# Weighted value sums of an attention stage: the turned weights become the stationary operand

## The chip, the cores and the metric

One core of one Trainium2 chip. The time is that of one execution of the whole program on the device, in microseconds (us); the profile is of one execution, taken on the chip. The engines by the profile's names: PE is TensorE's matmuls, PEld its loads of stationary operands, DVE is VectorE, ACT is ScalarE, POOL is GpSimd, SP is SyncE (here it only issues DMAs).

## What is computed

A decoder block on x of 4 x 1024 x 256 (fp32): relative-position self-attention with 16 heads of 16 columns, cross-attention over 77 positions, and an 8-expert mixture with a shared expert. The change lies in the self-attention, whose core is, for each of 4 batches and 16 heads:

```python
AC = jnp.einsum('bhid,bhjd->bhij', q + u_bias[None, :, None, :], k)
BD = jnp.einsum('bhid,hjd->bhij', q + v_bias[None, :, None, :], rp)
BD = _rel_shift(BD)
attn = jax.nn.softmax((AC + BD) * scale, axis=-1)
out = jnp.einsum('bhij,bhjd->bhid', attn, v)
```

## The kernel before

The program runs projections, then `build_attention`, then cross-attention and the experts. `build_attention` walks over 64 pairs of head and batch (`m`, called a head below), each with 8 tiles of 128 query rows: 512 tiles (`g`). Each engine has its own hand-written instruction order, a loop over slots `s`; semaphores join them. In one slot PE runs, in this order: the 8 transposes of tile s-10 (line 511: 128x128 exponentials from `sc` into PSUM tile `pp`), the selection product `combine` of tile s-11 (line 519), the products of the positions of tile s (line 469, 3 or 4 pieces, 1152 columns in all, into `pu`) interleaved with the 2 score products of tile s-8 (line 473, 512 columns each, into `pa`), and the weighted values of tile s-10 (line 530). The products of lines 469 and 473 take 48 rows each and lie in two halves of the array's rows.

For the weighted values the stationary operand is `vh`, 128 keys by 32 columns: 16 value columns of the head, a column of ones for the softmax's sum, and zeros. The turned weights `pt` (128 keys by 128 queries) move through it. Key tile j writes partitions 32 (j mod 4) onward of `po`, so four key tiles use four column groups of the array, and two rounds sum in PSUM. The result holds 4 partial sums, turned. ACT copies it to `pb` (`partials`, line 561), and `combine` multiplies the 128x128 `pb` as stationary operand by `sel` (128x17, a table of ones): this adds the four parts and turns the result back, to 17 columns per tile in `po`.
Around it: DVE copies `pp` to `pt` in two halves (`evacuate`, line 580) and adds scores and shifted positions with a running minimum (`total`, line 587). ACT takes exponentials (line 547) and copies the position products out of PSUM into `ub` (`keep_rows`, line 554). SP writes `ub` to a ring in HBM and reads it back skewed, which makes the relative shift. Once per head DVE fills `vh` (`values`), copies 8 finished tiles out of `po` (`take`, line 600) and divides and adds them (`finish`). `pt` has two buffers; `pp` one.

Further on, in the experts' routing, line 1467 turns tiles of tokens and line 1476 multiplies 128x128 fp32 tiles, as stationary operands, by the 8 columns of the router.

Of the kernel before, what the change touches and what calls it, by code (L numbers as in the profile page):

```python
# [4 lines left out]
fp32 = mybir.dt.float32  # L5
ALU = mybir.AluOpType
ACT = mybir.ActivationFunctionType
# [325 lines left out]
def build_attention(nc, t, d):  # L333
# [3 lines left out]
    with ctx:  # L337
        def sb(name, shape, dt):
            return ctx.enter_context(nc.sbuf_tensor(name, shape, dt))

        def sem(name):
            return t.ctx.enter_context(nc.semaphore(name))
# [13 lines left out]
        mn = sb("mn", [P, 4], fp32)  # L356
        rs = sb("rs", [P, TPB], fp32)
        on = sb("on", [P, TPB, VW], fp32)
        vh = sb("vh", [P, TPB, 32], fp32)
        pb = sb("pb", [P, 2, P], fp32)  # L360
        sel = sb("sel", [P, VW], fp32)
        pu = ctx.enter_context(nc.psum_tensor("pu", [P, 3, 512], fp32))
        pa = ctx.enter_context(nc.psum_tensor("pa", [P, L], fp32))
        pp = ctx.enter_context(nc.psum_tensor("pp", [P, 2, 512], fp32))
# [14 lines left out]
        s_pt = sem("s_pt")  # L379
        s_pv = sem("s_pv")  # L380
        s_fin = sem("s_fin")
        s_sel = sem("s_sel")
        s_vh = sem("s_vh")
        s_pb = sem("s_pb")
        s_comb = sem("s_comb")
        s_fs = sem("s_fs")

        ring = d["ring"]
# [2 lines left out]
        LAG = 8  # L391
        READ = 3
        TURN = LAG + 2
        SLOTS = NG + TURN + 2

        def valid(g):

            return 0 <= g < NG
# [6 lines left out]
        with nc.Block() as block:  # L405
            @block.gpsimd
            def _(pool):
                nc.gpsimd.memset(qv[:, :, L:QW].bitcast(fp32), 0.0).then_inc(s_pad, 1)
                nc.gpsimd.memset(vh[:, :, :], 0.0).then_inc(s_pad, 1)

                def load_positions(h):
                    for g, term in enumerate(TERMS):
                        pool.dma_start(rp[g * DH:(g + 1) * DH, h % 2, :].bitcast(fp32),
                                       d["rsplit"][term[1], h * DH:(h + 1) * DH, :]).then_inc(s_rp, 16)

                def load(dst, row, operand, side, m, s):
                    h, b = m // B, m % B
                    for g, term in enumerate(TERMS):
                        pool.dma_start(dst[row + g * DH:row + (g + 1) * DH, m % 2, 0:L].bitcast(fp32),  # L419
                                       d["qsplit"][operand, term[side], h * DH:(h + 1) * DH, b * L:(b + 1) * L]).then_inc(s, 16)  # L420

                load_positions(0)
                load(qv, 0, QV, 0, 0, s_qv)
                load(kk, HALF, KK, 1, 0, s_kq)
                load(qu, HALF, QU, 0, 0, s_kq)
                for m in range(NH - 1):
                    pool.wait_ge(s_u, m * TPB + 1)
                    if m % B == 0 and m // B + 1 < H:
                        load_positions(m // B + 1)
                    load(qv, 0, QV, 0, m + 1, s_qv)  # L430
                    pool.wait_ge(s_ac, m * TPB + 1)
                    load(kk, HALF, KK, 1, m + 1, s_kq)
                    load(qu, HALF, QU, 0, m + 1, s_kq)

            @block.sync
            def _(sp):
                sp.dma_start(sel[:, :], d["sel"]).then_inc(s_sel, 16)

                def write(g):
                    sp.wait_ge(s_ub, g + 1)  # L440
                    if g >= TPB:
                        sp.wait_ge(s_rd[g % 4], (g - TPB) // 4 * 16 + 16)
                    sp.dma_start(ring[g % TPB, :, :], ub[:, g % 4, :]).then_inc(s_wr[g % TPB], 16)

                def read(g):
                    sp.wait_ge(s_wr[g % TPB], (g // TPB + 1) * 16)
                    if g >= 4:
                        sp.wait_ge(s_sc, g - 3)
                    skew = ring[g % TPB, :, :].rearrange("p w -> (p w)")[P - 1:P - 1 + P * (UW - 1)]
                    sp.dma_start(bd[:, g % 4, :],  # L450
                                 skew.rearrange("(p w) -> p w", p=P)[:, 0:L]).then_inc(s_rd[g % 4], 16)

                for s in range(NG + READ):
                    if valid(s):
                        write(s)
                    if valid(s - READ):
                        read(s - READ)

            @block.tensor
            def _(pe):  # L460
                pe.wait_ge(s_pad, 1)
                pe.wait_ge(s_sel, 16)
                pe.wait_ge(t.s_ident, 16)

                def unshifted(m, h, it, edge, a, b):
# [47 lines left out]
                                                       t.ident[:, :])  # L513
                        last.then_inc(s_tr, 1)

                def combine(g):
                    it = g % TPB
                    pe.wait_ge(s_pb, g + 1)
                    nc.tensor.matmul(po[:, P + it * VW:P + (it + 1) * VW], pb[:, g % 2, :], sel[:, :],  # L519
                                     start=True, stop=True).then_inc(s_comb, 1)  # L520

                def weighted(g):
                    pe.wait_ge(s_pt, g * 2 + 2)
                    if g % TPB == 0:
                        pe.wait_ge(s_vh, g // TPB + 1)
                        if g > 0:
                            pe.wait_ge(s_fin, g // TPB)
                    for j in range(TPB):
                        c = 32 * (j % 4)
                        last = nc.tensor.matmul(po[c:c + 32, 0:P], vh[:, j, :], pt[:, g % 2, j * P:(j + 1) * P],  # L530
                                                start=j < 4, stop=j >= 4)
                    last.then_inc(s_pv, 1)

                for s in range(SLOTS):
                    if valid(s - TURN):
                        transposes(s - TURN)
                    if valid(s - TURN - 1):
                        combine(s - TURN - 1)
                    products(s, s - LAG)
                    if valid(s - TURN):  # L540
                        weighted(s - TURN)

            @block.scalar
            def _(act):
                def exponential(g):
                    act.wait_ge(s_sc, g + 1)
                    nc.scalar.activation(sc[:, g % 4, :], sc[:, g % 4, :], ACT.Exp, scale=-1.0,  # L547
                                         bias=mn[:, g % 4:g % 4 + 1]).then_inc(s_exp, 1)

                def keep_rows(g):  # L550
                    act.wait_ge(s_u, g + 1)
                    if g >= 4:
                        act.wait_ge(s_wr[(g - 4) % TPB], ((g - 4) // TPB + 1) * 16)
                    nc.scalar.activation(ub[:, g % 4, :].rearrange("p (c n) -> p c n", c=3),  # L554
                                         pu[:, :, 0:UB], ACT.Copy).then_inc(s_ub, 1)

                def partials(g):
                    act.wait_ge(s_pv, g + 1)
                    if g >= 2:
                        act.wait_ge(s_comb, g - 1)  # L560
                    nc.scalar.activation(pb[:, g % 2, :], po[:, 0:P], ACT.Copy).then_inc(s_pb, 1)  # L561

                for s in range(SLOTS):
                    if valid(s - LAG - 1):
                        exponential(s - LAG - 1)
                    if valid(s):
                        keep_rows(s)
                    if valid(s - TURN):
                        partials(s - TURN)

            @block.vector
            def _(dve):
                dve.wait_ge(s_pad, 2)

                def evacuate(g):
                    for c in range(2):
                        dve.wait_ge(s_tr, g * 2 + c + 1)
# [10 lines left out]
                                                   scale=1.0, scalar=3e38, op0=ALU.add, op1=ALU.min,  # L588
                                                   accum_out=mn[:, g % 4:g % 4 + 1]).then_inc(s_sc, 1)

                def values(m):
                    if m > 0:
                        dve.wait_ge(s_pv, m * TPB)
                    h, b = m // B, m % B
                    nc.vector.tensor_copy(vh[:, :, 0:VW].unsqueeze(2),
                                          t.vx[:, b * TPB:(b + 1) * TPB, h:h + 1, :]).then_inc(s_vh, 1)

                def take(m):
                    dve.wait_ge(s_comb, m * TPB + TPB)
                    nc.vector.tensor_copy(on[:, :, :], po[:, P:P + TPB * VW].rearrange("p (i e) -> p i e", e=VW))\  # L600
                      .then_inc(s_fin, 1)

                def finish(m):
# [10 lines left out]
                for s in range(SLOTS):  # L614
                    done = s - TURN - TPB
                    if done >= 0 and done % TPB == 0:
                        take(done // TPB)
                    if valid(s - TURN):
                        if (s - TURN) % TPB == 0:
                            values((s - TURN) // TPB)  # L620
                        evacuate(s - TURN)
                    if valid(s - LAG):
                        total(s - LAG)
                    if done >= 0 and done % TPB == 0:
                        finish(done // TPB)
# [1300 lines left out]
```

## Time and profile before

| | us |
|---|---|
| median of 3 runs | 2503.1 (2502.68 to 2509.22) |
| the profiled execution | 2504.54 |
| its span in the profile | 2502.7 |
| first transposes of the attention to the last | 167.4 to 1782.3 |

In the span PE is busy 85%, PEld 68%, DVE 75%, ACT 63%, and the mean granted clock of TensorE is 0.921 of full speed. Full speed is 2.4 GHz and the other level is 1.2 GHz, 0.50 in the profile. Shares are averages over stages with different limits, so the attention is read by itself, step by step.

### The profile page before, as it was taken

Reading aid. Unit: us, or ns where it says so; the run is one execution under the profiler, and the core shown is the slowest. Engines: PE = TensorE matmul, PEld = TensorE weight load, DVE = VectorE, ACT = ScalarE, POOL = GpSimd, SP = SyncE. Lnnn points to the kernel's source line nnn. Section 1 sums busy time; section 2 is a strip of 40 time slices with the busy share of each in tenths; the row PEclk is TensorE's granted clock in tenths of the full one; section 3 lists DMA queues with packets and bytes.
Section 4 is the critical chain, followed back from the end, with each engine's and each line's share of the span. In section 5 each row is a group of like instructions: output and inputs, shape, how many; then the busy total and the mean of one; then the engine's idle time right before and its main releaser. Section 6 shows DMA issues by size and latency. Waiting matters only on the chain. (4 is left out here: it accounts for less than half of the span.)

```text
span 2502.7 us, 57145 instructions
## 1 busy us (share of the span) xinstructions
PE 2131.8 (85%) x20980; PEld 1697.0 (68%) x20980; DVE 1874.9 (75%) x3583; ACT 1584.7 (63%) x2307; POOL 499.4 (20%) x820
## 2 busy tenths in 40 slices
PE   6968888888898888888988889898677999788993
PEld 3647767666676666766766766676455777678993
DVE  5538888788887788887887888788886777474564
ACT  2447777677776777777776777677334666434551
POOL 1022121212121121212121112111013000645134
PEclk8969999899998999999998999999888999598996
DMA  7799999999999999999999999999304000315444
GB/s 268 275 304 370 388 372 395 363 380 387 380 373 355 381 392 383 365 395 369 394 380 368 384 377 401 358 388 391 135 1 171 2 0 0 90 58 175 137 159 140
DMA packets 233839, 713.57 MB, mean 285 GB/s; under 512 B 34427, under 2 KB 71791, under 8 KB 232559
## 3 DMA queue, kind: packets, MB, share of 16 engines
q1 hardware_dynamic: 207471, 649.25, 69.1%
q0 software_dynamic: 26112, 60.87, 8.4%
q8 instruction: 165, 2.70, 0.4%
q14 instruction: 91, 0.75, 0.1%
HBM read 345.61 MB, written 364.38 MB: 284 GB/s over the span
## 5 line engine op out<-in xcount | busy, mean ns | idle before, releaser
L554 ACT ACTIVATE ub<-pu 128x1152 f32<-128x1152 f32 x512 | 580.2, 1133 | 417.8 <-DMA ring<-ub 274.9
L587 DVE CUSTOM_DVE_ANT_0 sc<-pa,bd 128x1024 f32<-128x1024 f32 x512 | 626.2, 1223 | 193.0 <-PE pa L473 167.4
L580 DVE COPY pt<-pp 128x512 f32<-128x512 f32 x1024 | 662.7, 685 | 69.1 <-PE pp L511 51.0
L511 PE MATMUL pp<-ident_sb,sc 128*128 128x128 f32 x4096 | 594.8, 291 | 0.9 <-ACT sc L547 0.9
L547 ACT ACTIVATE sc<-sc,mn 128x1024 f32<-128x1024 f32 x512 | 589.0, 1150 | 6.5 <-DVE mn L587 1.2
L511 PEld LDWEIGHTS pp<-ident_sb,sc 128*128 128x128 f32 x4096 | 467.5, 147 | 108.9 <-issue 107.5
L469 PE MATMUL pu<-rp,qv 48*128 48x384 f32 (+2 forms) x1920 | 444.8, 350 | 22.6 <-DMA qv<-qsplit 11.5
L530 PE MATMUL po<-pt,vh 128*32 128x128 f32 x8192 | 344.2, 288 | 98.9 <-DVE pt L580 91.7
L473 PE MATMUL pa<-kk,qu 48*128 48x512 f32 x1024 | 390.1, 462 | 0.0
L530 PEld LDWEIGHTS po<-pt,vh 128*32 128x32 f32 x8192 | 199.6, 112 | 225.6 <-DVE pt L580 196.4
L419 POOL DMA_DIRECT2D kk<-qsplit x192 | 91.9, 484 | 1291.9 <-PE pa L473 1291.5
L469 PEld LDWEIGHTS pu<-rp,qv 48*128 48x128 f32 x1920 | 301.8, 195 | 41.7 <-issue 13.6
L519 PE MATMUL po<-sel,pb 128*128 128x17 f32 x1024 | 185.9, 258 | 98.2 <-ACT pb L561 96.5
L519 PEld LDWEIGHTS po<-sel,pb 128*128 128x128 f32 x1024 | 164.3, 202 | 149.9 <-ACT pb L561 143.2
L473 PEld LDWEIGHTS pa<-kk,qu 48*128 48x128 f32 x1024 | 158.6, 194 | 0.2
L561 ACT ACTIVATE pb<-po 128x128 f32<-128x128 f32 x512 | 139.1, 272 | 24.2 <-PE po L530 22.9
L1109 ACT ACTIVATE ypT<-ypt 77x1024 f32<-77x1024 f32 x64 | 65.3, 1020 | 78.8 <-PE ypt L1033 78.8
L1780 DVE TENSOR_TENSOR xl<-pX,xh 128x256 fp32r<-128x256 f32 x110 | 46.6, 423 | 79.2 <-ACT xh L1602 78.9
L419 POOL DMA_DIRECT2D qv<-qsplit x192 | 91.9, 485 | 9.4 <-issue 9.4
L419 POOL DMA_DIRECT2D qu<-qsplit x192 | 91.9, 485 | 2.0 <-issue 2.0
L1023 PE MATMUL yps<-kbd,qT 128*128 (+1 forms) x256 | 83.2, 450 | 6.3 <-ACT qT L1096 6.2
L1519 PE MATMUL pGU<-wgu_high,xh 128*128 (+1 forms) x220 | 85.4, 388 | 2.5 <-DVE xl L1780 2.4
(209 smaller groups left out, 2697.9 us busy)
## 6 DMA issues: line engine op xcount, KB each, us to landing
ring<-ub SPq DMA_DIRECT2D x512, 576.0 KB, 10.0
bd<-ring SPq DMA_DIRECT2D x512, 512.0 KB, 9.0
qsplit<-parts SPq DMA_DIRECT2D x48, 512.0 KB, 3.9
qv<-qsplit POOLq DMA_DIRECT2D x192, 64.0 KB, 6.7
kk<-qsplit POOLq DMA_DIRECT2D x192, 64.0 KB, 5.4
qu<-qsplit POOLq DMA_DIRECT2D x192, 64.0 KB, 6.2
xsort<-zeros SPq DMA_DIRECT2D x16, 624.0 KB, 6.9
sorted_x<-xsort SPq DMA_DIRECT2D x78, 128.0 KB, 2.1
```

Of the source, the lines that this page charges most:

```text
L419: pool.dma_start(dst[row + g * DH:row + (g + 1) * DH, m % 2, 0:L].bitcast(fp32), d["qsplit"][operand, term[side], h * DH:(h + 1) * DH, b * ...
L469: return nc.tensor.matmul(pu[:, a // UB, a % UB:a % UB + b - a], qv[:, m % 2, row:row + P], rp[:, h % 2, col:col + b - a], start=True, sto ...
L473: return nc.tensor.matmul(pa[:, c * 512:(c + 1) * 512], qu[HALF:HALF + KR, m % 2, it * P:(it + 1) * P], kk[HALF:HALF + KR, m % 2, c * 512: ...
L511: last = nc.tensor.transpose(pp[:, c, j * P:(j + 1) * P], sc[:, g % 4, (4 * c + j) * P:(4 * c + j + 1) * P], t.ident[:, :])
L519: nc.tensor.matmul(po[:, P + it * VW:P + (it + 1) * VW], pb[:, g % 2, :], sel[:, :], start=True, stop=True).then_inc(s_comb, 1)
L530: last = nc.tensor.matmul(po[c:c + 32, 0:P], vh[:, j, :], pt[:, g % 2, j * P:(j + 1) * P], start=j < 4, stop=j >= 4)
L547: nc.scalar.activation(sc[:, g % 4, :], sc[:, g % 4, :], ACT.Exp, scale=-1.0, bias=mn[:, g % 4:g % 4 + 1]).then_inc(s_exp, 1)
L554: nc.scalar.activation(ub[:, g % 4, :].rearrange("p (c n) -> p c n", c=3), pu[:, :, 0:UB], ACT.Copy).then_inc(s_ub, 1)
L561: nc.scalar.activation(pb[:, g % 2, :], po[:, 0:P], ACT.Copy).then_inc(s_pb, 1)
L580: nc.vector.tensor_copy(pt[:, g % 2, c * 512:(c + 1) * 512], pp[:, c, :]).then_inc(s_pt, 1)
L587: nc.vector.tensor_tensor_reduce(out=sc[:, g % 4, :], in0=pa[:, :], in1=bd[:, g % 4, :], scale=1.0, scalar=3e38, op0=ALU.add, op1=ALU.min, ...
L1519: last = nc.tensor.matmul(gu_ps[:, s % 2, 0:2 * F], x_parts[a][:, s % 2, c, :], w, start=n == 0, stop=n == KC * 3 - 1)
```

## The change

`vh`, `pb`, `sel`, `partials`, `combine` and `values` go, with their semaphores. In `weighted` the 128x128 turned weights are the stationary operand, the 17 value columns of the head move (read from `t.vx` in place), and the 8 key tiles sum in PSUM into 17 columns of `po`. Each half of `pt` is waited for by itself, and `take` waits for the weighted matmuls in place of `combine`. The slot loop is one slot shorter.

```diff
-        SLOTS = NG + TURN + 2
+        SLOTS = NG + TURN + 1
...
-                sp.dma_start(sel[:, :], d["sel"]).then_inc(s_sel, 16)
...
-                def combine(g):
-                    it = g % TPB
-                    pe.wait_ge(s_pb, g + 1)
-                    nc.tensor.matmul(po[:, P + it * VW:P + (it + 1) * VW], pb[:, g % 2, :], sel[:, :],
-                                     start=True, stop=True).then_inc(s_comb, 1)
-
                 def weighted(g):
-                    pe.wait_ge(s_pt, g * 2 + 2)
-                    if g % TPB == 0:
-                        pe.wait_ge(s_vh, g // TPB + 1)
-                        if g > 0:
-                            pe.wait_ge(s_fin, g // TPB)
+                    m, h, b, it = place_of(g)
+                    if it == 0 and m > 0:
+                        pe.wait_ge(s_fin, m)
                     for j in range(TPB):
-                        c = 32 * (j % 4)
-                        last = nc.tensor.matmul(po[c:c + 32, 0:P], vh[:, j, :], pt[:, g % 2, j * P:(j + 1) * P],
-                                                start=j < 4, stop=j >= 4)
+                        if j % 4 == 0:
+                            pe.wait_ge(s_pt, g * 2 + j // 4 + 1)
+                        last = nc.tensor.matmul(po[:, it * VW:(it + 1) * VW], pt[:, g % 2, j * P:(j + 1) * P],
+                                                t.vx[:, b * TPB + j, h, :], start=j == 0, stop=j == TPB - 1)
                     last.then_inc(s_pv, 1)
...
                     if valid(s - TURN):
                         transposes(s - TURN)
-                    if valid(s - TURN - 1):
-                        combine(s - TURN - 1)
                     products(s, s - LAG)
                     if valid(s - TURN):
                         weighted(s - TURN)
...
-                def partials(g):
-                    act.wait_ge(s_pv, g + 1)
-                    if g >= 2:
-                        act.wait_ge(s_comb, g - 1)
-                    nc.scalar.activation(pb[:, g % 2, :], po[:, 0:P], ACT.Copy).then_inc(s_pb, 1)
...
-                def values(m):
-                    if m > 0:
-                        dve.wait_ge(s_pv, m * TPB)
-                    h, b = m // B, m % B
-                    nc.vector.tensor_copy(vh[:, :, 0:VW].unsqueeze(2),
-                                          t.vx[:, b * TPB:(b + 1) * TPB, h:h + 1, :]).then_inc(s_vh, 1)
-
                 def take(m):
-                    dve.wait_ge(s_comb, m * TPB + TPB)
-                    nc.vector.tensor_copy(on[:, :, :], po[:, P:P + TPB * VW].rearrange("p (i e) -> p i e", e=VW))\
+                    dve.wait_ge(s_pv, m * TPB + TPB)
+                    nc.vector.tensor_copy(on[:, :, :], po[:, 0:TPB * VW].rearrange("p (i e) -> p i e", e=VW))\
                       .then_inc(s_fin, 1)
```

## Rows read from the trace of the kernel before

**Rows 1.** The page's slices: 40 equal parts of the span, in tenths.
```profile
PEclk8969999899998999999998999999888999598996
DMA  7799999999999999999999999999304000315444
```

**Rows 2.** Stretch, busy (count) PE, PEld, DVE, ACT, POOL, clock, DMA, GB/s.
```profile
200.00:1850.00 1650.00, 1435.26 (x16062) 1127.33 (x16059) 1360.09 (x2438) 1185.92 (x1511) 291.16 (x598) 0.94 0.98 362
```

**Rows 3.** Groups by line: busy us, mean ns | idle before them, releaser.
```profile
L580 DVE COPY pt<-pp 128x512 f32<-128x512 f32 x1024 | 662.7, 685 | 69.1 <-PE pp L511 51.0
L587 DVE CUSTOM_DVE_ANT_0 sc<-pa,bd 128x1024 f32<-128x1024 f32 x512 | 626.2, 1223 | 193.0 <-PE pa L473 167.4
L547 ACT ACTIVATE sc<-sc,mn 128x1024 f32<-128x1024 f32 x512 | 589.0, 1150 | 6.5 <-DVE mn L587 1.2
L554 ACT ACTIVATE ub<-pu 128x1152 f32<-128x1152 f32 x512 | 580.2, 1133 | 417.8 <-DMA ring<-ub 274.9
...
L1476 PEld LDWEIGHTS pH<-zwr,zturned 128*128 128x128 f32 x128 | 29.2, 334 | 0.0
```

**Rows 4.** Tile pp: loads, duration ns min/median/max, first to last start.
```profile
L511 PEld LDWEIGHTS pp<-ident_sb,sc x4096: 137/141/232, 167.4 to 1782.3; 128*128 128x128 f32 x196
```

**Rows 5.** Loads of one slot at clock 1.0, in time: start us, us.
```profile
1003.20 0.86 PEld L511 LDWEIGHTS pp<-ident_sb,sc 128*128 128x128 f32 x8 [0.20 <-issue]
1004.28 0.30 PEld L519 LDWEIGHTS po<-sel,pb 128*128 128x128 f32 x2 [0.23 <-ACT pb L561]
1004.61 0.18 PEld L469 LDWEIGHTS pu<-rp,qv 48*128 48x128 f32 x1
...
1005.39 0.38 PEld L530 LDWEIGHTS po<-pt,vh 128*32 128x32 f32 x16 [0.26 <-DVE pt L580]
1005.96 0.31 PEld L511 LDWEIGHTS pp<-ident_sb,sc 128*128 128x128 f32 x3 [0.20 <-issue]
```

**Rows 6.** Loads of two slots at clock 0.50 (three pieces, then four).
```profile
765.30 0.29 PEld L469 LDWEIGHTS pu<-rp,qv 48*128 48x128 f32 x1
...
766.56 0.63 PEld L530 LDWEIGHTS po<-pt,vh 128*32 128x32 f32 x16 [0.44 <-issue]
...
767.57 1.57 PEld L511 LDWEIGHTS pp<-ident_sb,sc 128*128 128x128 f32 x8 [0.38 <-issue]
...
769.12 0.55 PEld L519 LDWEIGHTS po<-sel,pb 128*128 128x128 f32 x2
...
769.71 0.29 PEld L469 LDWEIGHTS pu<-rp,qv 48*128 48x128 f32 x1
...
771.07 0.63 PEld L530 LDWEIGHTS po<-pt,vh 128*32 128x32 f32 x16 [0.22 <-issue]
...
772.08 1.57 PEld L511 LDWEIGHTS pp<-ident_sb,sc 128*128 128x128 f32 x8 [0.38 <-issue]
```

**Rows 7.** The router's loads for one pair of tiles in order of time.
```profile
2155.17 1.83 PEld L1476 LDWEIGHTS pH<-zwr,zturned 128*128 128x128 f32 x8
```

**Rows 8.** The router's stretch and the one after it; columns as rows 2.
```profile
2152.00:2188.00 36.00, 35.95 (x177) 35.98 (x177) 16.66 (x14) 15.52 (x29) 32.74 (x30) 0.50 0.34 102
...
2198.00:2240.00 42.00, 40.08 (x274) 37.26 (x273) 35.81 (x104) 16.45 (x51) 18.30 (x19) 1.00 0.15 54
```

**Rows 9.** The attention's start and first dip in clock; columns as rows 2.
```profile
133.00:167.00 34.00, 13.91 (x42) 9.68 (x42) 1.88 (x3) 12.23 (x11) 12.31 (x27) 0.50 0.86 250
167.00:173.50 6.50, 6.07 (x39) 4.89 (x39) 4.04 (x8) 4.78 (x6) 1.15 (x3) 0.50 0.97 323
173.50:224.00 50.50, 45.21 (x557) 36.18 (x559) 44.93 (x80) 40.27 (x52) 8.57 (x18) 1.00 1.03 386
224.00:235.00 11.00, 11.00 (x91) 9.19 (x83) 7.07 (x12) 6.99 (x9) 0.00 (x0) 0.54 1.03 413
```

**Rows 10.** Waits on line 519: who for whom, us in total, times, longest.
```profile
DVE on L600 <- PE po L519: 51.3, 64, 1.5
```

More of the change, by code:

```diff
@@ L358, in build_attention @@
         on = sb("on", [P, TPB, VW], fp32)
-        vh = sb("vh", [P, TPB, 32], fp32)
-        pb = sb("pb", [P, 2, P], fp32)
-        sel = sb("sel", [P, VW], fp32)
         pu = ctx.enter_context(nc.psum_tensor("pu", [P, 3, 512], fp32))
@@ L381, in build_attention @@
         s_fin = sem("s_fin")
[L382 to L385, printed above, removed]
         s_fs = sem("s_fs")
@@ L408, in _ @@
                 nc.gpsimd.memset(qv[:, :, L:QW].bitcast(fp32), 0.0).then_inc(s_pad, 1)
-                nc.gpsimd.memset(vh[:, :, :], 0.0).then_inc(s_pad, 1)
                 def load_positions(h):
@@ L461, in _ @@
                 pe.wait_ge(s_pad, 1)
-                pe.wait_ge(s_sel, 16)
                 pe.wait_ge(t.s_ident, 16)
@@ L567, in _ @@
                         keep_rows(s)
-                    if valid(s - TURN):
-                        partials(s - TURN)
             @block.vector
             def _(dve):
-                dve.wait_ge(s_pad, 2)
                 def evacuate(g):
@@ L618, in _ @@
                     if valid(s - TURN):
-                        if (s - TURN) % TPB == 0:
-                            values((s - TURN) // TPB)
                         evacuate(s - TURN)
```

## The prediction

> **What bounds the kernel now.** I read the page's slices first, then the attention by stretches, the groups by line, and single slots in order of time. Between slices 5 and 28 the DMA engines are busy in nine tenths or more of each slice and the granted clock lies mostly at nine tenths [rows 1]; from 200 to 1850 us the DMA share is 0.98 and the clock 0.94 [rows 2]. The attention is 512 tiles. The last of the eight loads of a tile's transposes starts 0.7 us after the first (0.86 less 0.14), so 511 steps lie between 167.4 and 1782.3 - 0.7 = 1781.6 us [rows 4, 5]: 1614.2 / 511 = 3.159 us per step.
>
> One undisturbed slot at clock 1.0 takes 2.76 us (1003.20 to 1005.96) [rows 5]. DVE's work in it is two copies of 0.685 and one sum of 1.223, 2.59 us; ACT's two large ones are 1.150 and 1.133 [rows 3]. PE, DVE and DMA are thus near each other. The other 0.4 us of the mean step are of two kinds: waits on full DMA queues (ACT's copies of line 554 waited 274.9 us for the ring's writes [rows 3]), and stretches at the low clock such as 224 to 235 us, in which PE was busy all 11.00 us at clock 0.54 [rows 9]. A PE-bound slot at the low clock took 772.08 - 767.57 = 4.51 us [rows 6].
>
> **The change, part by part.**
>
> *Weighted values.* Sixteen loads of 32 columns in four column groups become sixteen loads of full 128x128 fp32 tiles, and instead of 128 columns 17 move after each. PE's time is then set by the loads. The nearest rows are the router's, which have the same shape: 128x128 fp32 stationary, 8 columns moving. Eight of those loads take 1.83 us from first start to last end, one is 0.334 [rows 3, 7]: (1.83 - 0.33) / 7 = 0.214 us from load to load, at clock 0.50 [rows 8]. At clock 1.0 half of that, 0.107; the transposes' eight full loads in 0.86 us agree with it (0.86 / 8 = 0.108) [rows 5]. So the weighted values cost 16 x 0.107 = 1.71 us per tile at the high clock and 16 x 0.214 = 3.42 at the low one. They cost now 0.57 (1005.39 to 1005.96) and 1.01 (771.07 to 772.08), turn to the next shape included [rows 5, 6]. If the 17 columns (0.03 us at the low clock) did not hide behind the next load, 3.42 would become 3.9; the router's 8 columns hid, so I keep 3.42.
>
> *Combine, partial copies, selection table, value copies.* Combine's stretch on PE, 0.33 us at the high clock (1004.28 to 1004.61) and 0.59 at the low one, is cut [rows 5, 6]. ACT's copy for it is cut too, but ACT, with 2.28 us of other work, is not what a longer PE step waits for. One small DMA and a once-per-head copy on DVE go; I cost them at nothing, since a longer PE step covers DVE.
>
> *Waits.* Weighted values now wait for each half of `pt` by itself. Transposes and products come before them on PE, and at the low clock the first four transposes are followed by about 2.3 us of PE work, more than a copy of 0.685 [rows 3]; I cost this wait at nothing. `take` waits for the last weighted matmul instead of combine; queued behind it on DVE are the next two `pt` copies, which cannot start before the next transposes anyway. It waited 51.3 us in 64 times before [rows 10], and that goes. The weighted values of a head's first tile wait for `take`; transposes and products of about 3 us stand ahead of it, so no cost.
>
> *The sum at the high clock.* From transposes to products 1.41 us now, less two combine loads (0.21) and a wait of 0.23: 0.97, and up to 1.2 if the turn of shapes costs more; I take 1.02, near the lower end because that wait is in the row. Products 0.78 now with a wait of 0.26 inside: 0.55 to 0.78, I take 0.70 [rows 5]. With 1.71 the step is 3.43 (3.2 to 3.7).
>
> *The sum at the low clock.* Transposes to products 769.71 - 767.57 = 2.14 now; less two combine loads at 0.214 it is 1.71; but the last transposed tile moves 128 columns after its load, where combine moved 17, and 128 columns take as long as a load: + 0.18, so 1.89 (ends 1.71 and 2.14). Products 1.36 with four pieces and 766.56 - 765.30 = 1.26 with three, which is one slot in four: 1.335 [rows 6]. With 3.42 the step is 6.645 (6.47 to 6.9).
>
> **Which clock.** This decides. The attention's first slots find the clock at 0.50 (133 to 167 us, PE mostly idle), and it rose at 173.5 us, after 6.5 us of full slots as they are now, packed weighted values among them [rows 9]. In later dips it came back in the same way, after a few slots with PE busy throughout (the one of 224 to 235 us stands for them) [rows 9]. The router's stretch is the other example: from 2152 to 2188 us PE and its loads were busy 35.95 and 35.98 of 36 us, a mix of transposes and narrow matmuls behind full loads, and the clock stayed at 0.50 throughout; when the narrow matmuls had ended and wide ones ran, it stood at 1.00 [rows 8]. In the changed slot half of the time at the low clock (3.42 of 6.645) is of the router's kind, and the wide packed matmuls that stood there are gone. PE is busy in both examples, so busy alone does not raise the clock. I therefore expect that the clock is low when the attention begins and does not rise until it ends.
>
> The Trainium skill speaks the other way ("TensorE: Matmul & The Clock Gate", section "Part 1: The HAM clock gate"): the throttled state is the default and sustained PE activity releases it. By that rule the changed PE, which hardly idles, would get the high clock, which is the first rival below with its time; the trace disagrees in the router's stretch [rows 8].
>
> **The forecast.** 511 steps of 6.645 are 3395.6 us; from 167.4 the last tile's transposes start at 3563.0. What follows took 2502.7 - 1781.6 = 721.1; the last tile's weighted values add about 2, and the last ten slots, without position products, save about 5. The span is 4281 us. The profiled execution was 1.84 longer than its span, and 1.4 over the median of three runs; 4283 us. The bounds of the turns give 4194 (6.47) and 4413 (6.9). DMA has no say: the same bytes in twice the time halve a share of 0.98.
>
> **The rivals.**
>
> 1. *The clock is high throughout.* PE never idles in the changed slot, and that is enough. Step 3.43, so 167.4 + 511 x 3.43 + 721 + 2 = 2643 us (2530 to 2780). At 3.43 us the DMA demand is 3.159 / 3.43 of now, and the waits for the ring go. Against it: the router's rows and the low clock at the start. 0.09.
>
> 2. *The clock swings.* It rises at times, when the transposes and products of a slot stand close, and falls at a head's boundary. Each ten slots at the high clock save 32 us. A third of them gives 3750, two thirds 3200; few swings give 4000 to 4180. Between 2780 and 4190 us, more of it at the upper end, since each rise has to come out of the low state. 0.12, of it 0.05 over 3850.
>
> 3. *Loads keep their high-clock price at the low clock.* With the 0.107 that the slot at 1.0 shows [rows 5], the low step is 6.645 - 16 x 0.107 = 4.93 and the time 3410. The router's 0.214 at clock 0.50 contradicts it [rows 3, 7, 8]. 0.01. The Trainium skill ("TensorE: Matmul & The Clock Gate", section "LDWEIGHTS (loading the stationary operand)") gives a load's time as its columns divided by 1.2 GHz, 107 ns for 128; this trace agrees at the high clock and not at the low one.
>
> 4. *Not slower.* The attention is bound by DMA at 3.159 us per step, and PE's added work fits into that. For this a full load with 17 columns would have to cost at most (3.159 - 1.02 - 0.70) / 16 = 0.09 us at the high clock, and the clock would have to be high. At 0.06 the PE step is 2.7, DMA is left as the bound, and a quieter head boundary could give back some 0.1 us per step: about 2450. For it: loads overlap matmuls, and the next load can start early. Against it: every row with full fp32 loads shows 0.107 or 0.214. 0.03.
>
> **How the numbers follow.** The forecast itself, 4190 to 4410, has 0.75. With the 0.05 of swings above 3850 it makes 0.80; the range is 3850 to 4410. What a measurement of this kernel can tell from no change is about 0.3%, 7.5 us. Slower by more than that: the forecast and the first three rivals, 0.97; the fourth is mostly faster, 0.02, and 0.01 within 0.3%.
>
> **What would show it.** Right: the clock row of the page at five tenths from the attention's start to its end, loads of line 519's successor, the `pt` loads, 0.21 us apart, 16 per tile, no wait of PE on `pt`, DVE and ACT idle for half of each step, a DMA share near 0.5, slots of 6.6 us. Wrong on the clock: `pt` loads 0.11 us apart and slots of 3.4 us. Wrong on the loads: spacing below 0.09 us at clock 1.0, or the waits for the ring still there. Wrong on the turns: slots of 6.4 or 6.9 us at clock 0.50 with loads at 0.21.

## The result

The changed kernel takes 4283.1 us (median of 4 runs, 4280.6 to 4284.7) against 2505.3 before (median of 4): a ratio of 1.709, 95% interval 1.706 to 1.712. The profiled execution took 4284.72, its span 4282.9.

The page's slices of the changed kernel, as [rows 1]:

```profile
PEclk9655555555555555555555555555555557897898
DMA  7766666666666666666666666666666640201344
```

The granted clock stands at five tenths through the attention, and the DMA engines are no longer busy all the time. Two stretches of 200 to 3550 us, as [rows 2]:

```profile
200.00:1850.00 1650.00, 1650.00 (x7403) 1482.27 (x7401) 682.21 (x1120) 555.71 (x498) 144.39 (x303) 0.50 0.62 182
1850.00:3550.00 1700.00, 1700.00 (x7602) 1524.53 (x7602) 702.39 (x1154) 562.70 (x505) 140.11 (x294) 0.50 0.61 177
```

PE is busy in every microsecond of them, at 0.50, where it was busy 1435 of 1650 us at 0.94 before. DVE and ACT do in 3350 us about what they did in half of that. Tile `pp` again, as [rows 4], and the groups of line 512 (the weighted values) and of the two copies beside it, as [rows 3]:

```profile
L500 PEld LDWEIGHTS pp<-ident_sb,sc x4096: 182/230/371, 166.2 to 3554.4; 128*128 128x128 f32 x196
```
```profile
L512 PEld LDWEIGHTS po<-vx,pt 128*128 128x128 f32 x8192 | 1784.7, 330 | 178.2 <-issue 137.7
...
L550 DVE COPY pt<-pp 128x512 f32<-128x512 f32 x1024 | 708.0, 691 | 1594.1 <-PE pp L500 1594.1
L534 ACT ACTIVATE ub<-pu 128x1152 f32<-128x1152 f32 x512 | 578.9, 1131 | 2227.7 <-PE pu L458 2227.7
```

The transposes run from 166.2 to 3554.4 us, where they ended at 1782.3. ACT's copy of the position products, which waited 274.9 us for the ring's writes [rows 3], now waits 2227.7 for PE. One slot, loads in order of time, as [rows 6] (the row of two more loads of line 458 is left out):

```profile
2003.48 1.76 PEld L500 LDWEIGHTS pp<-ident_sb,sc 128*128 128x128 f32 x8
2005.56 0.28 PEld L458 LDWEIGHTS pu<-rp,qv 48*128 48x128 f32 x1 [0.33 <-issue]
...
2006.82 3.48 PEld L512 LDWEIGHTS po<-vx,pt 128*128 128x128 f32 x16
2010.04 1.76 PEld L500 LDWEIGHTS pp<-ident_sb,sc 128*128 128x128 f32 x8
```

From transposes to transposes 6.56 us: 2.08 to the products, 1.26 to the weighted values, 3.22 to the next transposes. This slot has four pieces of position products; the slots of three pieces take the same three stretches, and most of those of four take 0.1 more for the products. The mean step is (3552.9 - 166.2) / 511 = 6.63 us, 3552.9 being the first load of the last transposes. The sixteen loads span 3.48 us, the last of them 0.333 long: 0.21 from load to load.

### The profile page after: what moved, and what is told of

Its sections match the earlier page's. It is cut to its first block and busy times, and to the rows that moved or that the text cites. A ratio compares the mean times of both kernels' runs of the same rounds, so it can differ in the third digit from the quotient of the medians.

```text
span 4282.9 us, 54008 instructions
## 1 busy us (share of the span) xinstructions
PE 4106.7 (96%) x19956; PEld 3624.1 (85%) x19956; DVE 1939.4 (45%) x3519; ACT 1519.9 (35%) x1795; POOL 499.3 (12%) x819
## 5 line engine op out<-in xcount | busy, mean ns | idle before, releaser
L512 PEld LDWEIGHTS po<-vx,pt 128*128 128x128 f32 x8192 | 1784.7, 330 | 178.2 <-issue 137.7
L512 PE MATMUL po<-vx,pt 128*128 128x17 f32 x8192 | 1840.4, 376 | 0.0
L534 ACT ACTIVATE ub<-pu 128x1152 f32<-128x1152 f32 x512 | 578.9, 1131 | 2227.7 <-PE pu L458 2227.7
L500 PE MATMUL pp<-ident_sb,sc 128*128 128x128 f32 x4096 | 997.3, 425 | 1.0 <-ACT sc L527 1.0
L500 PEld LDWEIGHTS pp<-ident_sb,sc 128*128 128x128 f32 x4096 | 899.2, 247 | 1.5 <-ACT sc L527 1.5
L458 PE MATMUL pu<-rp,qv 48*128 48x384 f32 (+2 forms) x1920 | 713.2, 517 | 22.3 <-DMA qv<-qsplit 11.3
L458 PEld LDWEIGHTS pu<-rp,qv 48*128 48x128 f32 x1920 | 501.4, 318 | 192.5 <-issue 179.1
L462 PE MATMUL pa<-kk,qu 48*128 48x512 f32 x1024 | 623.1, 708 | 0.0
L462 PEld LDWEIGHTS pa<-kk,qu 48*128 48x128 f32 x1024 | 254.5, 307 | 2.6 <-issue 2.6
L563 DVE COPY on<-po 128x136 f32<-128x136 f32 x64 | 19.1, 299 | 160.5 <-PE po L512 160.5
L994 PEld LDWEIGHTS ypt<-ident_sb,ss 128*77 128x77 f32 x512 | 60.6, 151 | 28.9 <-ACT ss L1075 23.3
L994 PE MATMUL ypt<-ident_sb,ss 128*77 128x128 f32 x512 | 68.7, 278 | 13.5 <-ACT ss L1075 13.5
```

The lines of the kernel that those rows point to most:

```text
L458: return nc.tensor.matmul(pu[:, a // UB, a % UB:a % UB + b - a], qv[:, m % 2, row:row + P], rp[:, h % 2, col:col + b - a], start=True, sto ...
L462: return nc.tensor.matmul(pa[:, c * 512:(c + 1) * 512], qu[HALF:HALF + KR, m % 2, it * P:(it + 1) * P], kk[HALF:HALF + KR, m % 2, c * 512: ...
L500: last = nc.tensor.transpose(pp[:, c, j * P:(j + 1) * P], sc[:, g % 4, (4 * c + j) * P:(4 * c + j + 1) * P], t.ident[:, :])
L512: last = nc.tensor.matmul(po[:, it * VW:(it + 1) * VW], pt[:, g % 2, j * P:(j + 1) * P], t.vx[:, b * TPB + j, h, :], start=j == 0, stop=j ...
L994: last = nc.tensor.transpose(probs_T_ps[:, h // 4, h % 4 * P:(h % 4 + 1) * P], probs[:, u % SLOTS, h, :], t.ident[:, :])
```

## The experiments

The first three runs below were executed once each; their effects are far above the 0.3% by which executions of one kernel differ here.

### What holds the clock down: the same loads with more columns behind them

```diff
-                        last = nc.tensor.matmul(po[:, it * VW:(it + 1) * VW], pt[:, g % 2, j * P:(j + 1) * P],
-                                                t.vx[:, b * TPB + j, h, :], start=j == 0, stop=j == TPB - 1)
+                        at = ((b * TPB + j) * H + h) * VW
+                        wide = min(7 * VW, NT * H * VW - at) if True else VW
+                        last = nc.tensor.matmul(po[:, it * VW:it * VW + wide], pt[:, g % 2, j * P:(j + 1) * P],
+                                                vx_flat[:, at:at + wide], start=j == 0, stop=j == TPB - 1)
```

(`vx_flat` is `t.vx` with its last three dimensions as one.)

> The changed kernel with 119 columns moving behind each load in place of 17 (the head's 17 value columns and those that lie behind them in memory; the surplus sums land in columns that later tiles overwrite). Loads, waits and output are the same. Theory (the narrow matmuls leave the clock at 0.50): the clock goes to 1.0 for most of the attention, loads of the turned weights lie 0.107 us apart, slots take 3.4 us, and the time is about 2645 us (2530 to 2780). Rival 1 (the full loads, or eight sums in a row into the same columns of PSUM, set the pace and the clock): clock stays at 0.50, 4283 us or more. Rival 2 (119 columns don't hide behind a load): at clock 1.0 the slot is 16 x 0.1 longer, about 3400 us.

2729.1 us. A stretch of its attention, columns as rows 2, and one slot's loads:

```profile
200.00:1900.00 1700.00, 1700.00 (x14057) 1528.02 (x14057) 1206.49 (x2129) 1078.15 (x946) 274.11 (x573) 1.00 1.00 335
```
```profile
1501.04 0.91 PEld L500 LDWEIGHTS pp<-ident_sb,sc 128*128 128x128 f32 x8
1502.12 0.18 PEld L458 LDWEIGHTS pu<-rp,qv 48*128 48x128 f32 x1 [0.17 <-issue]
...
1502.88 1.86 PEld L516 LDWEIGHTS po<-vx,pt 128*128 128x128 f32 x16 [0.18 <-issue]
1504.65 0.91 PEld L500 LDWEIGHTS pp<-ident_sb,sc 128*128 128x128 f32 x8
```

Seven times the columns, the same loads, and the kernel is 1554 us faster, because the clock is 1.00 in all of these 1700 us. PE is busy throughout here as in the changed kernel, so the share of busy time did not tell which clock it had. Of the 1778 us that the change costs, 1554 thus go with the clock; 224 are left at the high clock, where the slot of 3.61 us is still longer than the 3.16 of the kernel before. Both rivals fall: the sum of eight matmuls into the same columns of PSUM is there in both, and the 119 columns hide behind the loads. The slot was sized too small: 1.08, 0.76 and 1.77 us, together 3.61, where the sum at the high clock had 1.02, 0.70 and 1.71. 511 x 0.18 = 92 us, which is the distance from 2645 but for 8.

### Do the narrow slots fail to raise the clock, or to hold it?

```diff
-                        wide = min(7 * VW, NT * H * VW - at) if True else VW
+                        wide = min(7 * VW, NT * H * VW - at) if m < 2 else VW
```

> As the run with 119 moving columns, but only for the first two heads (16 tiles); from there on 17 columns as in the changed kernel. It asks whether the narrow slots only fail to raise the clock, or also fail to hold it. Theory A (they don't hold it): the clock is at 1.0 in the 16 tiles and back at 0.50 within a few slots after them; 16 x 3.2 = 50 us saved at most, about 4235 us. Theory B (they hold it once it is high, and the state at the attention's start decided): slots of 3.4 us to the end, about 2650 us. Between (a stall at some head's boundary loses the clock): the time tells after how many heads.

4230.6 us. Stretches, columns as rows 2, and the loads at the turn from 119 columns to 17:

```profile
174.00:230.00 56.00, 56.00 (x465) 50.17 (x463) 39.05 (x68) 34.39 (x31) 8.58 (x18) 1.00 0.99 323
230.00:240.00 10.00, 10.00 (x69) 8.98 (x68) 6.85 (x13) 6.09 (x6) 0.00 (x0) 0.77 0.98 351
240.00:300.00 60.00, 60.00 (x271) 53.83 (x270) 24.53 (x40) 20.39 (x19) 5.71 (x12) 0.50 0.66 187
300.00:3500.00 3200.00, 3200.00 (x14330) 2872.40 (x14330) 1321.88 (x2170) 1066.99 (x957) 270.21 (x567) 0.50 0.61 179
```
```profile
229.72 1.86 PEld L516 LDWEIGHTS po<-vx,pt 128*128 128x128 f32 x16 [0.25 <-issue]
231.42 0.94 PEld L500 LDWEIGHTS pp<-ident_sb,sc 128*128 128x128 f32 x8
...
233.30 1.86 PEld L516 LDWEIGHTS po<-vx,pt 128*128 128x128 f32 x16 [0.19 <-issue]
```

The first narrow weighted values begin at 229.72 us, the second at 233.30; the record of the clock falls at 235.3, with PE never idle. In the 3200 us after 300 it did not rise again. The low state at the attention's start is therefore not needed for the low clock: the slots with 17 columns neither raised the clock nor held it. The run also shows the narrow loads at the high clock: sixteen in 1.86 us, in a slot of 3.58 us (229.72 to 233.30), about as long as the 3.61 of the slot with 119 columns.

### What a load costs: half of them

```diff
-                    for j in range(TPB):
-                        if j % 4 == 0:
-                            pe.wait_ge(s_pt, g * 2 + j // 4 + 1)
+                    for j in range(TPB // 2):
+                        if j % 2 == 0:
+                            pe.wait_ge(s_pt, g * 2 + j // 2 + 1)
                         last = nc.tensor.matmul(po[:, it * VW:(it + 1) * VW], pt[:, g % 2, j * P:(j + 1) * P],
-                                                t.vx[:, b * TPB + j, h, :], start=j == 0, stop=j == TPB - 1)
+                                                t.vx[:, b * TPB + j, h, :], start=j == 0, stop=j == TPB // 2 - 1)
```

> The changed kernel with only four of the eight key tiles in the weighted values (the output leaves out half of the keys): 8 loads per tile in place of 16. Theory (0.214 us per load at the low clock, all on the path): slots of 6.63 - 8 x 0.214 = 4.92 us at clock 0.50, about 3410 us. Rival (something else than the loads sets the step, such as the wait for the turned weights): above 4000 us. Rival (half as many narrow matmuls let the clock rise): slots near 2.6 to 2.8 us, 2400 to 2600 us.

3407.2 us. A stretch and one slot's loads:

```profile
200.00:2600.00 2400.00, 2400.00 (x10597) 2071.55 (x10598) 1335.01 (x2192) 1088.46 (x975) 281.48 (x589) 0.50 0.83 244
```
```profile
1505.81 1.76 PEld L500 LDWEIGHTS pp<-ident_sb,sc 128*128 128x128 f32 x8
...
1509.15 1.78 PEld L512 LDWEIGHTS po<-vx,pt 128*128 128x128 f32 x8 [0.44 <-issue]
1510.67 0.48 PEld L500 LDWEIGHTS pp<-ident_sb,sc 128*128 128x128 f32 x2
```

Eight loads fewer per tile save 4283.1 - 3407.2 = 875.9 us, 875.9 / (512 x 8) = 0.214 us each. The clock stays at 0.50. The Trainium skill ("TensorE: Matmul & The Clock Gate", section "LDWEIGHTS (loading the stationary operand)") gives the time of a load in ns as its columns divided by 1.2, by which I estimate 107 ns for 128 columns. The run with 119 columns agrees with that at clock 1.00 (sixteen in 1.86 us, the last some 0.19 long: 0.11 from load to load); this run at 0.50 does not, with twice that.

### What the dropped work had cost

The taking away alone, in the kernel before: no partial-sum copy, no selection product; `take` waits for the weighted matmuls and copies the first columns of `po`, and a copy stands in place of `finish`'s reciprocal.

```diff
-                    if valid(s - TURN - 1):
-                        combine(s - TURN - 1)
...
-                    if valid(s - TURN):
-                        partials(s - TURN)
...
```

> The kernel before without the partial-sum copy and the selection product (the output lacks the sum of the four parts, their turning back and the division): the part of the change that only takes away. Theory (the slot before was near bound by DMA and DVE as well): 0.33 us of PE and 0.27 of ACT per slot go, DVE's 2.65 stays; slots of 2.65 at best and the same waits for the ring, about 2420 us (2370 to 2480). Rival (combine's stretch lay on the path in every slot): 511 x 0.33 = 169 less, 2335 us or below. Rival (hidden): 2500 us.

2491.4 us, ratio 0.995 (0.993 to 0.997): the expected gain of 3% was a half per cent. The copy of the position products in this run, which stands where [rows 3] has line 554, and a wait of PE's loads, as [rows 10]:

```profile
L552 ACT ACTIVATE ub<-pu 128x1152 f32<-128x1152 f32 x512 | 579.6, 1132 | 477.9 <-DMA ring<-ub 372.0
```
```profile
PEld pu L469 <- ACT ub L552: 281.6, 270, 5.0
```

The wait for the ring grew from 274.9 to 372.0 us. What PE no longer did, it spent waiting: its loads for the position products waited 281.6 us for ACT's copies, where they had waited 13.5, and those copies waited for the ring. Two runs ask whether DMA was the bound. First, half of the bytes that come back from the ring (the other half of `bd` is filled with zeros once):

```diff
-                    sp.dma_start(bd[:, g % 4, :],
-                                 skew.rearrange("(p w) -> p w", p=P)[:, 0:L]).then_inc(s_rd[g % 4], 16)
+                    sp.dma_start(bd[:, g % 4, 0:L // 2],
+                                 skew.rearrange("(p w) -> p w", p=P)[:, 0:L // 2]).then_inc(s_rd[g % 4], 16)
...
```

> The kernel before with only the first half of the columns read back from the ring (512 in place of 1024; the rest is zero, so the output lacks half of the position terms): 256 KB of some 1166 KB per tile less. It measures what bounded the kernel before. Theory (DMA bytes): the step goes from 3.16 us to DVE's 2.61 to 2.75, 2230 to 2330 us. Rival (the engines' waits on each other set 3.16 us): 2480 to 2510 us.

2322.3 us, ratio 0.925 (0.922 to 0.928). Its groups:

```profile
L588 DVE CUSTOM_DVE_ANT_0 sc<-pa,bd 128x1024 f32<-128x1024 f32 x512 | 625.4, 1221 | 39.0 <-PE pa L474 39.0
...
L555 ACT ACTIVATE ub<-pu 128x1152 f32<-128x1152 f32 x512 | 580.4, 1134 | 175.1 <-PE pu L470 171.4 <-DMA ring<-ub 3.7
```

and a stretch of it, columns as rows 2:

```profile
200.00:1550.00 1350.00, 1236.00 (x15359) 996.37 (x15362) 1245.52 (x2237) 1159.62 (x1452) 277.48 (x582) 1.00 0.99 338
```

The wait for the ring is gone (3.7 us), the clock's dips with it, and most slots take 2.61 us, which is DVE's work (two copies and a sum, 2.59). The DMA share is still 0.99: that column did not tell a bound from none here, the wait did. Whether it is the fewer bytes or the earlier end of each read that helps, no run separates.

> The run without partial copy and selection, with the same half of the ring read (output lacks what both leave out). Theory (once DMA is out of the way DVE's 2.61 us per slot stands in the way of the selection's 0.33 us of PE): within 1% of half_read. Rival (PE is then the bound): 511 x 0.2 to 0.33 less than half_read, 100 to 170 us.

2266.6 us, ratio to before 0.903 (0.900 to 0.906); to half_read 2266.6 / 2322.3 = 0.976, between the theory (1%) and the rival. With DMA out of the way the selection is worth 56 us. Most of it lies at the heads' boundaries, where `take` on DVE had waited for the selection product on PE (46.6 us in half_read's waits, 0.8 in this run's): the first slot of a head takes 2.68 us in place of 3.53 (medians from transposes to transposes), the other slots mostly 2.61 in both.

### Other parts and a version

One part of the change alone, in the kernel before:

```diff
-                    pe.wait_ge(s_pt, g * 2 + 2)
...
+                        if j % 4 == 0:
+                            pe.wait_ge(s_pt, g * 2 + j // 4 + 1)
                         c = 32 * (j % 4)
```

> The kernel before with one part of the change alone: the packed weighted values wait for each half of the turned weights by itself. Theory (DMA, DVE and the clock's dips bound the slot before; PE's waits fill what they leave): within 0.5% of before, 2490 to 2510 us. Rival (the wait for the second half lay on the path): 511 x 0.2 less, about 2400 us.

2513.0 us, ratio 1.002 (1.000 to 1.003): nothing. Then also the selection product behind the products, and `take` behind the copies (the lines of `take` are left out):

```diff
-                    if valid(s - TURN - 1):
-                        combine(s - TURN - 1)
                     products(s, s - LAG)
+                    if valid(s - TURN - 1):
+                        combine(s - TURN - 1)
...
```

> The kernel before, with the halves waited for separately and the selection product moved behind the products, so that PE doesn't wait for ACT's copy of the partial sums; take comes after the copies of the turned weights on DVE. Same work. Theory as for the run without the selection (other bounds remain): 2480 to 2505 us. Rival (the two waits of 0.23 and 0.26 us per slot lay on the path): 2300 to 2400 us.

2507.5 us, ratio 1.000 (0.9985 to 1.0013): the small gain that was expected did not come, and PE's 143.2 us of load waits on ACT's partial copies were not worth anything. In their place PE's loads waited 166.4 us for ACT's copies of the position products. Then the next head's loads spread over the head (POOL's order):

```diff
-                    pool.wait_ge(s_u, m * TPB + 1)
+                    pool.wait_ge(s_u, m * TPB + 3)
...
                     load(qv, 0, QV, 0, m + 1, s_qv)
+                    if m > 0:
+                        pool.wait_ge(s_ac, m * TPB - 3)
+                        load(qu, HALF, QU, 0, m, s_kq)
                     pool.wait_ge(s_ac, m * TPB + 1)
                     load(kk, HALF, KK, 1, m + 1, s_kq)
-                    load(qu, HALF, QU, 0, m + 1, s_kq)
...
```

> The kernel before with the next head's loads spread over a head's slots in place of a burst of nine at its beginning (position queries two slots later, score queries four slots after the keys). Same bytes. Theory (slots 0 to 3 of a head take 3.0 to 4.2 us because the burst delays the ring, and PE's idling there lets the clock fall): these slots go to 2.7 to 3.0 us, the low clock falls from 173 us to under 90, time 2350 to 2450 us. Rival (DMA is full all the time, so bytes alone count): 2490 to 2510 us.

2497.1 us, ratio 0.995 (0.994 to 0.997). The stretches at 0.50 between the first and last transposes sum to 125.5 us, where they were 173.4 before, but the time hardly moved, and ACT's wait for the ring was 292.7. The time is the rival's, by which bytes alone count.

> Both edits of order_alone and loads_spread. Theory: the gain of loads_spread and at most 1% more, 2330 to 2440 us. Rival: 2480 to 2510 us.

2492.5 us, ratio 0.994 (0.991 to 0.996): the fastest full computation here, 0.6% under the kernel before. The expected 2330 to 2440 was missed for the same reason.

## Why the prediction was right, point by point

*The load's price.* Forecast 0.214 us at the low clock, from the router's loads. Measured 0.214, from the run with half of the keys. Shown.

*The clock.* Forecast low from the attention's start to its end, because the router's narrow matmuls had left it at 0.50 with PE busy. Measured so; the run with 119 columns shows that the columns behind the loads make the difference, and the run with two wide heads that the state at the start doesn't. The argument leaned on that start more than was needed: narrow slots lose a high clock as well. The Trainium skill ("TensorE: Matmul & The Clock Gate", section "Part 1: The HAM clock gate") says that the throttled state is the default and that activity releases the throttle. Read with the profile's busy share for activity, the trace disagrees: PE was busy in all of 3350 us, at 0.50.

*The turns.* Forecast 1.89, 1.26 and 3.42 for a slot of three pieces; measured 2.08, 1.26 and 3.22. The first and last are off by 0.19 and 0.20 in opposite ways, since the first load of the next transposes starts that much ahead of the turn that I had counted: it begins 3.22 us after the first of the sixteen, where their own loads end at 3.48. The sum, 6.57 against 6.56 to 6.57, doesn't notice: the two terms were each wrong and cancel. The products of four pieces were forecast at 1.36; most took that, but 63 slots took 1.26, so the mean step is 6.63 and not 6.645, about 9 us over 511 steps.

*The sum.* The last transposes were forecast at 3563.0, or 3558 with the last slots' saving, and their first load was at 3554.4 - 1.5 = 3552.9: 5 us early. What follows was forecast at 723 and took 4282.9 - 3552.9 = 730.0: 7 us late; in the other runs of these edits it lay between 721 and 727. The agreement of the total to the microsecond is thus luck in part; the mechanism is good to some 5 to 10 us.

*Costed at nothing.* The wait for each half of `pt`, `take`'s new wait and the table's DMA: DVE and ACT idle for more than half of the slot. Loads of line 512 waited 33 us for line 550's copies, in 73 waits of at most 0.7, where none was forecast. `take`'s wait was forecast to go; it grew from 51.3 us [rows 10] to 160.5 in 64 times. It delayed nothing that PE needed, since all 1024 copies of line 550 still waited for the transposes. So the cost was nothing, as forecast, though these waits were not. The DMA share was 0.62 and 0.61, not near 0.5, although the bytes per second halved as forecast (362 to 182 GB/s).

*The rivals.* The high clock throughout did not come by itself, but where it was brought about by hand its time was 2729, within the stated 2530 to 2780, with the slot sized 0.18 too small. Swings did not occur. Loads at their high-clock price are excluded by 0.214. Not slower is excluded.

*The view of the kernel before.* The prediction put PE, DVE and DMA near each other and two kinds of loss beside them. The later expectations, built on that, were wrong four times: that dropping the selection gives 3%, that spreading the loads gives 2 to 6%, alone or with the new order, and that the selection is worth under 1% without the DMA bound. The run with half of the read back shows DMA as the first bound: without that half the time is 7.5% shorter, the clock's dips that go with it included. The waits of PE followed from that bound, since they came back elsewhere when they were taken away.

## What to carry to other kernels

Before an operand that moves is made narrow behind full fp32 loads, look for a stretch of the same shape in the trace and read two things there, the time from load to load and the granted clock; here that stretch was the router's, and it gave both. A PE busy at 100% can be running at half clock, and widening what moves behind a load, at no cost in loads, can be faster than keeping it narrow. To learn whether DMA bounds a stage, halve its bytes or read who waits for it; a busy share near 1 stood in runs with a wait of 275 us and with one of 4.

## What the runs showed that was not expected

The prediction had only said that narrow slots would not raise the clock. They also lost it: it fell 5.6 us after the first narrow weighted values began, after some 60 us at 1.00, with PE busy for all of it; only the columns behind each load had changed, from 119 to 17. And taking work off PE in the kernel before added time at the low clock: with the selection dropped, the stretches at 0.50 between the first and last transposes sum to 213.3 us, against 173.4 with it.
